# Last feed-forward: rounding to the 4-bit grid moved from VectorE to TensorE, in PSUM

**Profile.** The page is one execution under the profiler, slowest core; times in us unless marked ns, Lnnn a source line. Parts: engine busy times, 40 slices in busy tenths (PEclk is TensorE's granted clock), DMA queues, the critical chain, the costliest instruction groups (busy, mean ns, idle before and its releaser), DMA issues.

```text
span 1053.8 us, 29990 instructions
## 1 busy us (share of the span) xinstructions
PE 890.6 (85%) x11473; PEld 690.8 (66%) x11473; DVE 870.6 (83%) x2284; ACT 679.1 (64%) x1740; POOL 579.6 (55%) x691
## 2 busy tenths in 40 slices
PE   8999999999999960899969999988889999634553
PEld 5888879988887840467538888844467778312222
DVE  6998987878899974257659999879978999799997
ACT  5888864368777730255438887868767888544553
POOL 6444402243457677312188888245653788677644
PEclk9999999999999975899979999989999999755555
DMA  8770000000000011555311111000000000000000
GB/s 222 167 270 3 2 2 2 2 2 3 3 17 28 27 40 51 148 161 170 94 35 33 33 32 33 7 1 1 2 2 2 2 2 2 2 5 16 16 21 26
DMA packets 60527, 44.43 MB, mean 42 GB/s; under 512 B 15196, under 2 KB 55781, under 8 KB 59366
## 3 DMA queue, kind: packets, MB, share of 16 engines
q1 hardware_dynamic: 55718, 34.09, 11.0%
q0 software_dynamic: 4096, 8.34, 2.8%
q10 hardware_dynamic: 576, 0.13, 0.1%
HBM read 23.73 MB, written 18.87 MB: 40 GB/s over the span
## 4 chain that ended last, share of the span: by engine, by line
PE 54%; DVE 18%; POOL 12%; issue 9%; ACT 3%; DMA 2%; DVEq 1%; POOLq 0%; SPq 0%; ACTq 0%
PE ps L777 9%; PE ps L735 8%; PE ps L708 6%; PE ps L618 4%; POOL big L1248 4%; PE ps L749 3%; PE ps L821 3%; PE ps L812 3%; PE ps L813 3%; PE ps L528 2%; PE ps L672 2%; PE ps L628 2%; POOL q_out L1278 2%; DVE big L1847 2%; DVE q_r L1780 2%
## 5 line engine op out<-in xcount | busy, mean ns | idle before, releaser
L1975 DVE TENSOR_REDUCE rowmax<-ps 128x16 f32<-128x1024 f32 x128 | 155.4, 1214 | 25.4 <-PE ps L708 24.4
L1981 DVE TENSOR_TENSOR sm<-ps,rowmax 128x512 f32<-128x512 f32 x256 | 164.7, 685 | 3.4
L1084 ACT ACTIVATE pr<-ps 128x512 f32<-128x512 f32 x256 | 139.0, 595 | 42.5 <-PE ps L777 37.9
L777 PE MATMUL ps<-cst,sm 128*128 128x128 f32 x1024 | 140.3, 278 | 10.2 <-DVE sm L1981 7.6
L735 PE MATMUL ps<-vbd,pr 128*64 128x18 f32 x4096 | 141.6, 212 | 0.4 <-ACT pr L1084 0.3
L735 PEld LDWEIGHTS ps<-vbd,pr 128*64 128x64 f32 x4096 | 133.9, 138 | 5.0 <-ACT pr L1084 1.2
L777 PEld LDWEIGHTS ps<-cst,sm 128*128 128x128 f32 x1024 | 112.7, 141 | 25.3 <-issue 16.9
L1407 POOL TENSOR_SCALAR xn<-x_sb,mv_all,rstd_all 128x128 f32<-128x128 f32 x122 | 97.8, 802 | 35.6 <-PE ps L672 28.2
L963 ACT ACTIVATE qbd<-ps,bqp,cst 128x128 f32<-128x128 f32 x256 | 104.9, 465 | 6.7 <-PE ps L688 2.8
L1248 POOL DMA_INDIRECT big<-expert_out,row_g x64 | 68.8, 1075 | 38.6 <-DMA expert_out<-xn_all 23.0
L1264 POOL DMA_INDIRECT slots<-xn_all,row_s x64 | 64.9, 1014 | 32.9 <-DVE sm L1981 16.7
(11 more groups left out here) (311 smaller groups left out, 2365.7 us busy)
## 6 DMA issues: line engine op xcount, KB each, us to landing
slots<-hT SPq DMA_DIRECT2D x8, 1024.0 KB, 10.9
sm<-slots SPq DMA_DIRECT2D x32, 256.0 KB, 3.1
expert_out<-xn_all SPq DMA_DIRECT2D x16, 256.0 KB, 2.9
ew<-in_L_ffn_w SPq DMA_DIRECT2D x24, 128.0 KB, 2.6
out<-x_sb SPq DMA_DIRECT2D x32, 64.0 KB, 1.5
slots<-xn_all,row_s POOLq DMA_INDIRECT x64
big<-expert_out,row_g POOLq DMA_INDIRECT x64, 2.7
x_sb<-in_x SPq DMA_DIRECT2D x1, 512.0 KB, 4.6
```

The costliest lines, as they stand in the source:

```text
L777: last = nc.tensor.transpose(turned[b][:, r * P:(r + 1) * P], sm[x][:, c:c + P], ident)
L1084: nc.scalar.activation(pr[y][:, b, :], turned[b], ACT.Exp, scale=SCALE).then_inc(p_ready[y], 1)
L1975: v.tensor_reduce(row3, sc, AX.X, ALU.max).then_inc(rowmax_ready[x], 1)
L1981: v.tensor_tensor(sm[x][:, :].rearrange("p (r g k) -> p r g k", r=RG, k=S)[:, part], sc[:, part], row3[:, part].unsqueeze(3).broadcast_to( ...
```

**Starting point.**

| | us |
|---|---|
| time, median of 3 | 1056.95 (1055.46 to 1057.76) |
| the profiled execution, time / span | 1055.61 / 1053.8 |
| first measuring of the last feed-forward starts | 913.57 |
| GpSimd starts the scaling of pair 0 / pair 14 (fourteen steps of 8.15) | 928.74 / 1042.83 |
| the three rounding passes of VectorE in a late step (L1847 x2, L1850, L1851) | 1.28 + 1.23 + 0.43 |
| last residual starts | 1050.34 |

**Reference program.**

```python
def fake_quant_nvfp4(x, global_scale):
    xb = x.reshape(sh[:-1] + (sh[-1] // BLOCK, BLOCK))        # BLOCK = 16
    amax = jnp.max(jnp.abs(xb), axis=-1, keepdims=True)
    sc = jnp.clip(amax / FP4_MAX * global_scale, 0.0, FP8_MAX)
    sc8 = sc.astype(jnp.float8_e4m3fn).astype(jnp.float32)
    dq = sc8 / global_scale
    safe_dq = jnp.where(dq == 0.0, 1.0, dq)
    a = jnp.clip(jnp.abs(xb) / safe_dq, 0.0, FP4_MAX)
    q = jnp.sign(xb) * _FP4_VALS[jnp.digitize(a, _FP4_MIDS)]
    return (q * dq).reshape(sh)
...
gate_out = nvfp4_linear(x, gate_w, s_in[0])
up_out = nvfp4_linear(x, up_w, s_in[0])
hidden = jax.nn.silu(gate_out) * up_out
return nvfp4_linear(hidden, down_w, s_in_down[0])
```

**Change tried.** For pairs 0 to 14 of the last feed-forward VectorE no longer rounds. GpSimd clamps the quotients to +-6 and raises the magnitudes (now bf16, in two buffers) to at least 1.5 x 2^22. The clamped quotients are put into PSUM, for pair 0 by a product with the 32-bit identity, for the others by a copy of ScalarE. Onto them TensorE adds the magnitudes and takes them away again, by products with the bf16 identity and with minus the identity. VectorE multiplies the sums by the scales, straight from PSUM, which GpSimd did before. The gate products of a step now share one PSUM bank, the lift products come after the rounding products, and the turning of the side rows comes a step ahead; the order within a step changes on TensorE, ScalarE and VectorE. The last pair keeps the old way. The two raisings of magnitudes on GpSimd, of the side rows too, are written as a minimum and a maximum in one instruction.

```diff
@@ -161,7 +161,7 @@
 
-        return FP4_WEIGHT_STEPS + MEASURE_STEPS * (g + 1) + ROUND_STEPS * max(g - 1, 0)
+        return FP4_WEIGHT_STEPS + MEASURE_STEPS * (g + 1)
 
@@ -188,6 +188,7 @@
         ident_b = sb("ident_b", [P, P], BF16)
+        minus_b = sb("minus_b", [P, P], BF16)
         dup_b = sb("dup_b", [P, P], BF16)
@@ -270,8 +271,9 @@
         fp4_in = [late[:, p * HW:(p + 1) * HW] for p in range(2)]
-        fp4_r, fp4_m = [late[:, 2 * HW:3 * HW], q_r[:, 0:HW]], late[:, 3 * HW:4 * HW]
-        fp4_b = [late[:, 4 * HW:4 * HW + HW // 2].bitcast(BF16), q_b[:, 0:HW]]
+        fp4_r = [late[:, 2 * HW:3 * HW], q_r[:, 0:HW]]
+        fp4_m = late[:, 3 * HW:4 * HW].bitcast(BF16).rearrange("p (k n) -> p k n", k=2)
+        fp4_b = q_b[:, 0:HW]
         fp4_s = late[:, 5 * HW:5 * HW + 7 * (HW // Q16)].rearrange("p (n b) -> p n b", n=7)
@@ -337,7 +339,12 @@
         outputs = bank(1, 3)[:, P:(1 + NS) * P].rearrange("p (s d) -> p s d", s=NS)
-        fp4_ps = bank(1, 2)[:, 0:3 * (HW // Q16)].rearrange("p (n b) -> p n b", n=3)
+        fp4_ps = lifts[:, 0, 0:3 * (HW // Q16)].rearrange("p (n b) -> p n b", n=3)
+        sums = ps[:, 5:7, :]
+
+        def gate_bank(px, s):
+            return bank(s, 1) if px == 0 else bank(0, 1)
+
         T_XN, T_O, T_CTX, T_ROUTED = (slice(n * P, (n + 1) * P) for n in range(4))
@@ -897,23 +905,40 @@
 
+            def turn_side(px):
+                pe.wait_ge(side_steps, SIDE_STEPS * (px * NS // SIDE + 1))
+                turn_quantised(1, px * XW, side_q)
+
+            def take_quotients():
+                for n, part in enumerate(HALVES):
+                    pe.wait_ge(quotients[1], n + 1)
+                    nc.tensor.matmul(sums[:, n, :], ident, fp4_r[0][:, part], start=True, stop=False, skip_group_check=True).then_inc(summed, 1)
+
+            def round_quotients(g):
+                for n, part in enumerate(HALVES):
+                    pe.wait_ge(raised, DIVIDE_STEPS * g + NS + n + 1)
+                    pe.wait_ge(summed, SUM_STEPS * g + (2 * n + 1 if g > 0 else NS))
+                    nc.tensor.matmul(sums[:, n, :], ident_b[:, :], fp4_m[:, g % 2, part], start=False, stop=False, skip_group_check=True)
+                    nc.tensor.matmul(sums[:, n, :], minus_b[:, :], fp4_m[:, g % 2, part], start=False, stop=True, skip_group_check=True).then_inc(summed, 1)
+
             def ffn3(d, px, h, ph, done):
-                if px is not None:
-                    pe.wait_ge(side_steps, SIDE_STEPS * (px * NS // SIDE + 1))
-                    turn_quantised(1, px * XW, side_q)
-                    for s in range(NS):
-                        pe.wait_ge(xnT_ready[NS - 1], IT * FFN3 + px + 1)
-                        pe.wait_ge(hid_ready[NS - 1], IT + px)
-                        for n in range(2):
-                            last = nc.tensor.matmul(lifts[:, s, :] if n else bank(s, 1), xqT[s], wT[:, 2 + n, :], start=True, stop=True,
-                                                    skip_group_check=True)
-                        last.then_inc(h_psum[s], 1)
+                g = d - 2 if 0 <= d - 2 < FP4_LAST else None
+                if d == 1:
+                    turn_side(1)
                 if ph is not None:
-                    pe.wait_ge(q_ready[1], ph + 1)
                     for s in range(NS):
...
                             pe.wait_ge(q_ready[1], ph + 2)
+                        elif ph == FP4_LAST or s == 0:
+                            pe.wait_ge(q_ready[1], ph + 1)
                         turn_hidden(s, turned_hidden(ph, s))
+                if px is not None:
+                    pe.wait_ge(xnT_ready[NS - 1], IT * FFN3 + px + 1)
+                    pe.wait_ge(hid_ready[NS - 1], IT + px)
+                    nc.tensor.matmul(gate_bank(px, 0), xqT[0], wT[:, 2, :], start=True, stop=True, skip_group_check=True).then_inc(h_psum[0], 1)
+                if g == 0:
+                    take_quotients()
+                if ph is not None:
                     for s in range(NS):
@@ -921,6 +946,18 @@
                         last.then_inc(y_ready[s], 1)
+                if px is not None:
+                    pe.wait_ge(gate_ready[0], IT + px + 1)
+                    nc.tensor.matmul(gate_bank(px, 1), xqT[1], wT[:, 2, :], start=True, stop=True, skip_group_check=True).then_inc(h_psum[1], 1)
+                if g is not None:
+                    round_quotients(g)
+                if px is not None:
+                    pe.wait_ge(quant_step[1], inverses_found(px - 1))
+                    for s in range(NS):
+                        last = nc.tensor.matmul(lifts[:, s, :], xqT[s], wT[:, 3, :], start=True, stop=True, skip_group_check=True)
+                    last.then_inc(h_psum[NS - 1], 1)
+                if d >= 1 and d + 1 < IT:
+                    turn_side(d + 1)
 
@@ -1011,8 +1048,14 @@
                         act.wait_ge(quotients[1], 2 * g + n + 1)
-                    m = lifts[:, n, :] if last else fp4_m[:, part]
+                        if g > 1:
+                            act.wait_ge(summed, SUM_STEPS * (g - 1))
+                    m = lifts[:, n, :] if last else fp4_m[:, g % 2, part]
                     nc.scalar.activation(m, fp4_r[last][:, part], ACT.Abs, scale=2.0 ** 22).then_inc(lifted, 1)
+                if 0 < g < FP4_LAST:
+                    act.wait_ge(q_ready[1], g)
+                    for n, part in enumerate(HALVES):
+                        nc.scalar.activation(sums[:, n, :], fp4_r[0][:, part], ACT.Copy).then_inc(summed, 1)
 
@@ -1056,8 +1099,8 @@
                 for s in range(NS):
-                    act.wait_ge(h_psum[s], IT + px + 1)
-                    nc.scalar.activation(gate[s][:, :], bank(s, 1), ACT.Silu, scale=unscale[:, 0:1]).then_inc(gate_ready[s], 1)
+                    act.wait_ge(h_psum[s], IT + px + 1 if s == 0 or px == 0 else IT + 2 * px)
+                    nc.scalar.activation(gate[s][:, :], gate_bank(px, s), ACT.Silu, scale=unscale[:, 0:1]).then_inc(gate_ready[s], 1)
 
@@ -1199,15 +1242,18 @@
             def ffn3(d, px, h, ph, done):
-                if 0 <= d - 2 <= FP4_LAST:
-                    magnitudes(d - 2)
-                if px is not None:
-                    empty_quantised(FFN3, px)
-                    gates3(px)
+                if d == 1:
+                    empty_quantised(FFN3, 1)
                 if ph is not None:
...
                     empty_hidden(IT + ph, [turned_hidden(ph, s) for s in range(NS)])
+                if 0 <= d - 2 <= FP4_LAST:
+                    magnitudes(d - 2)
+                if px is not None:
+                    gates3(px)
+                if d >= 1 and d + 1 < IT:
+                    empty_quantised(FFN3, d + 1)
                 if side_at(T + 2 + d, 7) is not None:
@@ -1299,18 +1345,26 @@
                 if g > 0:
-                    pool.wait_ge(rounded, g)
+                    pool.wait_ge(lifted, 2 * g)
+                    pool.wait_ge(summed, SUM_STEPS * (g - 1) + NS)
                 for part in HALVES:
                     over_blocks(fp4_r[0][:, part], fp4_in[g % 2][:, part], fp4_s[:, 5 + g % 2, part.start // Q16:part.stop // Q16], Q16, ALU.mult
-                                ).then_inc(quotients[1], 1)
-
-            def fp4_scaled(g):
-                if g > 0:
-                    pool.wait_ge(hqT_psum[NS - 1], IT + g)
-                last = int(g == FP4_LAST)
-                for n, part in enumerate(HALVES if last else (slice(0, HW),)):
-                    pool.wait_ge(rounded, g + 1 + n)
-                    over_blocks(q_out[:, XW + part.start:XW + part.stop], fp4_b[last][:, part], fp4_s[:, 2 + g % 3, part.start // Q16:part.stop // Q16], Q16,
+                                ).then_inc(raised, 1)
+                for n, part in enumerate(HALVES):
+                    pool.wait_ge(raised, DIVIDE_STEPS * g + n + 1)
+                    nc.gpsimd.tensor_scalar(fp4_r[0][:, part], fp4_r[0][:, part], 6.0, -6.0, ALU.min, ALU.max).then_inc(quotients[1], 1)
+
+            def fp4_raised(g):
+                for n, part in enumerate(HALVES):
+                    m = fp4_m[:, g % 2, part]
+                    pool.wait_ge(lifted, 2 * g + n + 1)
+                    nc.gpsimd.tensor_scalar(m, m, 2.0 ** 100, 1.5 * 2.0 ** 22, ALU.min, ALU.max).then_inc(raised, 1)
+
+            def fp4_scaled_last():
+                pool.wait_ge(hqT_psum[NS - 1], IT + FP4_LAST)
+                for n, part in enumerate(HALVES):
+                    pool.wait_ge(rounded, n + 1)
+                    over_blocks(q_out[:, XW + part.start:XW + part.stop], fp4_b[:, part], fp4_s[:, 2 + FP4_LAST % 3, part.start // Q16:part.stop // Q16], Q16,
                                 ALU.mult).then_inc(q_ready[1], 1)
@@ -1338,7 +1392,7 @@
                 pool.wait_ge(side_sizes, m + 1)
-                side_step(m, 7, nc.gpsimd.tensor_scalar(side_m, side_m, 1.5 * 2.0 ** 22, None, ALU.max))
```

(60 more changed lines are left out.)

**Effect.** The edit cost 1.4% of the run time.

The changed kernel takes 1070.54 us (median of 6, 1069.51 to 1073.09) against 1055.54 us (1055.20 to 1057.76) for the kernel before on the same chip: a ratio of 1.0142 (95% interval 1.0126 to 1.0157), so 15.0 us slower. The profiled execution took 1072.41 us, its span is 1070.6 us.

What follows compares the result with a forecast made beforehand. The prediction took a loop of waits between scalings to bound the last feed-forward: about +6 us over fourteen steps, 1 or 2 us back at the first scaling, the end unchanged, sum +4 us, 1061 us, between 1044 and 1072.

Steps and rivals of the forecast that it cites:

- VectorE would be relieved and would no longer bound the step: Last feed-forward: three rounding passes leave VectorE, about 2.9 us a step; VectorE alone would allow steps near 6.0 us.
- a loop from one scaling to the next: Last feed-forward: each operation from one pair's scaling to the next waits for the one before; 9.4 us at low clock.
- the clock of TensorE would stand between its levels: Steps of the last feed-forward: 9.4 us at the low clock, 7.7 at the upper; between them, 8.6 us was taken.
- all fourteen steps would take 8.6 us: Last feed-forward: 8.6 us a step against an average of 8.15 before, adding about 6 us over fourteen steps.
- the end would stay as it was: End of the last feed-forward: it keeps the old way for the last pair, so no time was added.
- an earlier first scaling would give 1 or 2 us back: Start of the last feed-forward: the first scaling comes earlier, giving 1 or 2 us back; 32-bit identity paid only once.

**Why the prediction had the direction and missed the size.**

The kernel became 15.0 us slower; 4 us were forecast. **The main cause of the loss is the order in which the changed kernel queues its work, not the amount of it.** With three changes of order and the same work (TensorE's rounding products ahead of the second gate product, ScalarE's magnitudes of the side rows at the head of its step, and its magnitudes of the last pair ahead of the emptying of pair 14), the kernel took 0.9937 of the time before (0.9917 to 0.9958), 21.6 us less than the changed kernel. The forecast was made up of +6 us for fourteen steps, 1 or 2 us back at the first scaling and nothing at the end; between the two profiled executions these measured +13.6, -3.8 and +3.8 us. (Scaling is the multiplication of a pair's rounded values by their scales; a step goes from one scaling to the next.)

- **That VectorE would be relieved and would no longer bound the step: right.** Its share of a late step fell from 96% to 66%. A late step could not use that and grew from 7.57 to 8.66 us.
- **That a loop from one scaling to the next (turning, emptying, magnitudes, copies, first gate, second gate product, rounding) would set the step at about 8.6 us: right in the mechanism for the ordinary steps, and right in size partly by luck.** The chain of waits shows just these pieces in this order, and the late steps took 8.66 us. With the rounding products put ahead of the second gate product, so that ScalarE's gate left the loop, a late step took 7.71 us and the kernel 1.0035 of the time before instead of 1.0142, 11.3 us less, the largest of the three gains. The size had been made from 9.4 us at TensorE's lower clock, less 0.8 for a clock between its levels. The chain took 8.88 us with TensorE's pieces about as long as sized for the lower clock or longer (turning 1.05 us for 1.06, rounding 1.89 as sized, second gate product 0.61 instead of 0.47); what was shorter were ScalarE's magnitudes, copies and gate and the hand-offs, 2.98 us instead of 3.67. The clock gave back no more than about 0.4 us, by a turning of 0.62 us instead of 1.04, and that in three of the seven late steps, with about half of it in a fourth.
- **That the clock of TensorE would stand between its levels: right, though it gave less than was taken for it.** It was granted 0.61 in late steps after and 0.56 before, so a lower clock explains none of the loss.
- **That all fourteen steps would take 8.6 us: the step that failed.** This term was sized at +6 us and measured +13.6. Twelve steps took 8.51 us on average, but two took 12.60 and 12.95. GpSimd was taken to have room for its passes, and by busy time it had (55% of a late step); but its queue held a wait for ScalarE's magnitudes of the side rows (the layer's own inputs, quantised beside the pairs) ahead of the next pair's quotients. It stood 5.57 us there in each of the two steps, and ScalarE, which is in the loop, then waited 3.19 and 3.44 us for those quotients. With the side rows' magnitudes at the head of ScalarE's step the two steps took 8.88 and 9.22 us and the kernel 7.2 us less. The kernel before also took longer at these two places of the pipeline, 10.45 us, which an average of 8.15 us hid. The cause there was another, as VectorE was busy for 9.78 us of the second; but it told that the side rows load some steps more than others.
- **That the end would stay as it was, because the last pair keeps the old way: wrong.** From the end of pair 14's scaling to the start of the last residual it took 9.35 us instead of 5.58. The last pair's operations are unchanged, but ScalarE now empties pair 14 first, and the last pair's magnitudes wait behind that. With them put ahead, the stretch from the start of that scaling to the last residual fell from 10.57 to 8.13 us, against 7.51 in the kernel before; the kernel's own time showed 0.28% less, with intervals that overlap.
- **That an earlier first scaling would give 1 or 2 us back: too small.** From the first measuring to the end of the first scaling it took 13.29 us instead of 17.10, which is 3.8 us. The first pair's 32-bit products, 3.27 us on the chain, are already contained in the 13.29.

Of the 16.8 us between the two profiled executions, 3.2 lie ahead of the first measuring of this feed-forward, and most of that varies from run to run. At the first raising of the side rows' magnitudes on GpSimd, some 85 us earlier, the changed kernel was 2.3 us behind (830.82 against 828.50 us), but in the five traces of the changed code this point lies between 828.10 and 831.91, on both sides of the kernel before. From there to the first measuring the changed code took 85.9 to 86.7 us, against 85.1 in the one trace of the kernel before. Whether this last 0.8 to 1.7 us belongs to the change stays open.

**What to carry to other kernels.**

When work moves off the engine that bounds a stage, follow one item through the programs of all the engines and write down the loop that comes back to the next item: every operation that merely stands ahead in a queue belongs to it, as ScalarE's gate did here for 1 us a step. Then look for the steps in which an engine with low busy time waits inside its queue for something rare, and look at the last item, which runs behind the new order even where its own operations stay. A move of work that loses can win by order alone: the same operations went from 1.4% slower to 0.6% faster.

**What the runs showed of the hardware.**

- **A GpSimd maximum alone took longer than a minimum and a maximum in one instruction.** On 128 x 512 f32 values the maximum alone took 1.50 us in the kernel before, and both together took 0.61 us in the changed one, eight times each, nearly without spread:

```profile
L1341 POOL TENSOR_SCALAR hT<-hT x8: 1494/1498/1499, 828.5 to 969.4; 128x512 f32<-128x512 f32 x8
```

```profile
L1395 POOL TENSOR_SCALAR hT<-hT x8: 612/613/614, 830.8 to 977.7; 128x512 f32<-128x512 f32 x8
```

- **VectorE and GpSimd passes that ran side by side in the kernel before were longer than elsewhere.** A rounding pass on VectorE with both inputs in SBUF (L1850) took 2.17 us instead of 1.23, beside GpSimd passes of 1.71 and 1.47 us, which took 1.27 (L1345) and 0.61 (L1346) elsewhere:

```profile
941.52 1.71 POOL L1345 TENSOR_TENSOR hT<-hT 128x512 bf16<-128x512 f32 x1
942.14 2.17 DVE L1850 SCALAR_TENSOR_TENSOR big<-big 128x1024 bf16<-128x1024 f32 x1
943.32 1.47 POOL L1346 TENSOR_SCALAR hT<-hT 128x512 bf16<-128x512 bf16 x1
```

Their ends come one after another: at 943.23, 944.31 and 944.79 us, so the second and the third ended 1.08 and 0.48 us after the pass ahead, a little less than each takes alone. The changed kernel's scaling has one large input in PSUM, and its GpSimd clamps took 0.61 us each time. The Trainium skill, "SBUF — State Buffer", section "SBUF: two separate sides", says that a VectorE operation with two SBUF inputs and a GpSimd operation that reads SBUF exclude each other on a shared pair of ports. The stretched passes before agree with that, while no run here isolated it.
